# Two transformer layers on eight cores: passes folded out of VectorE, two down pieces multiplied back by it, idle products and new orders

### Which function is being tuned?

```python
x = x + attn0(layernorm(x), ctx)                 # softmax over 128 keys, scale 16 ** -0.5
def quant_w(w, idx):                             # int4 blocks of 16 along the input
    s = max(max(abs(w_block)) / 7.0, 1e-8); return round(clip(w_block / s, -8, 7)) * s
A, g = quant_act(layernorm(x), ri_in)            # fp8 blocks, g from the greatest magnitude of all
h = silu(A @ quant_w(w_gate).T * g) * (A @ quant_w(w_up).T * g)
Am, gm = quant_act(h, ri_mid)                    # needs the greatest |h|, and columns of h in another order
x = x + Am @ quant_w(w_down).T * gm
x = x + attn1(layernorm(x), ctx, mask)
x = x + layernorm(x) @ dequant(packed).T + bias
```

### What does the change do?

No product is changed but for folding. What it does:

- **Scale and sign folded away.** The queries are multiplied by minus the scale when they are copied out, so `minima` (one reduce) replaces `greatest` and `negated`. The absolute values are divided by 7 by ScalarE, and the floor 1e-8 is in the second magnitude pass, so `piece_scale` is gone for all nine pieces.
- **Down pieces 7 and 8** are both multiplied back by VectorE (`scaled_back`), GpSimd keeps 0 to 6.
- **Residuals** 1 and 2 are added by TensorE, which multiplies X by the identity into the bank of the sum; the means are taken from that bank, and one copy brings X back.
- **Idle products** `window_idle` in the middle.
- **Loads.** The first query weights wait for `ctx`, the value weights are issued a quad later, at most three down gathers and two turned gathers are in flight, and the query and output weights of attention 1 wait for the last gathered set of h.
- **Orders** of all four compute engines and of GpSimd are new, and the two input banks are used in another order.

```diff
@@ SyncE
+                sp.wait_ge(S["ctx_loaded"], 16)
                 sp.dma_start(wq0, t["wq0"]).then_inc(S["wq0_loaded"], 16)
...
-                    sp.wait_ge(S["p_ready"], 4 * (k + 4))
+                    sp.wait_ge(S["p_ready"], 4 * (k + 5))
                     sp.dma_start(wv1[:, k], t["wv1"][:, k]).then_inc(S["wv1_loaded"], 16)
...
+                sp.wait_ge(h_gathered[0], 16 * KC)
                 sp.wait_ge(S["qp_psum"], 2)
                 load_query(0)
@@ GpSimd
+                    if k >= IN_FLIGHT:
+                        pool.wait_ge(down_loaded[k % IN_FLIGHT], 16 * (k // IN_FLIGHT))
...
-                piece_back(7)
                 rounded_hidden()
@@ TensorE
-                    if n:
+                    if n > BY_POOL:
+                        pe.wait_ge(S["scaled_back"], n - BY_POOL)
+                    elif n:
                         pe.wait_ge(S["piece_s_read"], n)
                     spread(scale_bank, 0, n).then_inc(S["piece_s_turned"], 1)
...
+                def window_idle(n):
+                    pe.wait_ge(S["qs_ready"], 1)
+                    keep_clock(BANK(6), n)
...
+                def residual():
+                    pe.wait_ge(S["piece_round"], N_PIECES)
+                    pe.wait_ge(S["x0_ready"], 1)
+                    pe.matmul(psY1, ident[:], X[:], start=True, stop=False)
...
+                pe.wait_ge(S["x1_ready"], 1)
+                pe.matmul(psY, ident[:], X[:], start=True, stop=False)
@@ ScalarE
-                    act.activation(sizes[0:rows, :, 0:w], weights_of(n), ACT.Abs).then_inc(S["sizes_ready"], 1)
+                    act.activation(sizes[0:rows, :, 0:w], weights_of(n), ACT.Abs, scale=1.0 / INT4_MAX).then_inc(S["sizes_ready"], 1)
...
-                                       bias=negm[:, n % 2, q:q + 1], scale=float(E0) ** -0.5).then_inc(S["p_ready"], 1)
+                                       bias=lowest[:, n % 2, q:q + 1], scale=-1.0).then_inc(S["p_ready"], 1)
...
+                act.activation(QT[:], by_k(BANK(4)), ACT.Copy, scale=-float(E0) ** -0.5).then_inc(S["qt_ready"], 1)
@@ VectorE
-                    dve.tensor_tensor(source_of(n), sizes[0:rows, 0, 0:w], sizes[0:rows, 1, 0:w], ALU.max).then_inc(S["mags_done"], 1)
+                    dve.scalar_tensor_tensor(source_of(n), sizes[0:rows, 0, 0:w], LEAST, sizes[0:rows, 1, 0:w], ALU.max, ALU.max).then_inc(S["mags_done"], 1)
...
+                    dve.tensor_reduce(lowest[:, n % 2], psS(n).rearrange("p (q k) -> p q k", q=4), AX.X, ALU.min).then_inc(S["lowest_ready"], 1)
...
                 hidden(2)
+                greatest_hidden()
+                piece_max(7)
+                piece_inverse(7)
+                guard(1)
+                piece_max(8)
+                piece_inverse(8)
                 piece_round(7)
-                greatest_hidden()
-                piece_max(8)
-                piece_scale(8)
-                piece_inverse(8)
-                guard(1)
-                piece_round(8)
+                scaled_back(7)
                 quantised(2)
                 quantised(1)
-                last_back(8)
+                piece_round(8)
+                scaled_back(8)
                 quantised(0)
...
-                dve.tensor_tensor(X[:], psY1, X[:], ALU.add).then_inc(S["x1_ready"], 1)
-                dve.wait_ge(S["x1_ready"], 1)
-                moments(2)
+                moments(2, psY1)
                 centre(2)
+                dve.tensor_copy(X[:], psY1).then_inc(S["x1_ready"], 1)
```

250 lines of the change are left out of this document (113 added, 137 removed).

### What did one profiled run look like?

How to read it: one execution, slowest core, us unless ns; L and a number is a source line. 1 busy time by engine, 2 the same in 40 slices (tenths; PEclk the granted TensorE clock), 3 DMA queues, 4 the chain that set the end, 5 groups by cost and what they waited for, 6 DMA issues and landing times.

```text
span 266.1 us, 2691 instructions; the slowest of 8 cores (257.4 to 266.1 us)
## 1 busy us (share of the span) xinstructions
PE 214.5 (81%) x944; PEld 134.5 (51%) x944; DVE 144.4 (54%) x229; ACT 96.1 (36%) x143; POOL 104.7 (39%) x104
## 2 busy tenths in 40 slices
PE   5589969939997599798121589888889999999864
PEld 2485757638643599774111233443355545556431
DVE  3004955694989958689459995316344235321141
ACT  2046965456840648363400000213342323233100
POOL 4522673840763086408786260114432311311010
PEclk9599985868999799999855556999999999999999
DMA  6999697854003801100830195199940441340001
GB/s 180 300 292 327 206 259 199 203 145 158 0 1 39 318 0 42 39 0 30 307 107 10 62 344 227 21 269 250 360 207 20 158 159 25 133 160 0 0 0 39
DMA packets 9292, 37.20 MB, mean 140 GB/s; under 512 B 1360, under 2 KB 3424, under 8 KB 6848
## 3 DMA queue, kind: packets, MB, share of 16 engines
q1 hardware_dynamic: 6464, 26.43, 30.2%
q0 software_dynamic: 2816, 10.62, 14.0%
HBM read 36.06 MB, written 0.98 MB: 139 GB/s over the span
## 4 chain that ended last, share of the span: by engine, by line
PE 63%; DVE 22%; issue 7%; ACT 4%; DMA 3%; SPq 0%; ACTq 0%; DVEq 0%
PE ps L486 31%; PE ps L725 7%; PE ps L481 6%; PE ps L492 4%; DVE piece_small L1112 3%; DMA wkv<-in_wkv 3%; PE ps L595 3%; PE ps L553 3%; PE ps L603 3%; DVE act_area L1175 3%; PE ps L528 2%; PE ps L567 2%; DVE down_area L1123 2%; DVE piece_small L1117 2%; ACT piece_wide L872 2%
## 5 line engine op out<-in xcount | busy, mean ns | idle before, releaser
L334 POOL TENSOR_TENSOR up_area<-up_area,SCL 128x512 f32<-128x512 f32 (+1 forms) x24 | 27.7, 1184 | 24.6 <-ACT up_area L884 13.5
L486 PE MATMUL ps<-wo,a 128*128 128x512 f32 x64 | 28.9, 595 | 0.8 <-ACT a L853 0.8
L486 PE MATMUL ps<-AT,up_area 128*128 128x128 f32 x176 | 22.0, 287 | 1.3 <-ACT V L853 1.3
L352 POOL TENSOR_TENSOR AT<-wkv,maskT 128x512 f32<-128x512 f32 x8 | 10.1, 1266 | 31.9 <-ACT wkv L1041 26.6
L486 PEld LDWEIGHTS ps<-AT,up_area 128*128 128x128 f32 x176 | 21.5, 203 | 1.4 <-issue 1.4
L1207 DVE RECIPROCAL sums<-ps 128x4 f32<-128x4 f32 x8 | 1.5, 182 | 37.3 <-PE ps L603 37.3
L492 PE MATMUL ps<-idle 128*128 128x512 bf16 x56 | 17.3, 444 | 3.9 <-issue 2.2
L725 PE MATMUL ps<-down_area,AT 128*128 128x512 f32 (+1 forms) x24 | 17.3, 890 | 2.2 <-issue 2.2
L486 PEld LDWEIGHTS ps<-wo,a 128*128 128x128 f32 x64 | 11.5, 190 | 12.6 <-issue 12.5
L1137 DVE TENSOR_REDUCE mx<-ps 128x4 f32<-128x512 f32 x8 | 5.4, 681 | 23.0 <-PE ps L553 18.5
L344 POOL TENSOR_TENSOR weights<-attn_tokens,rope_q 128x512 f32<-128x512 f32 x8 | 10.8, 1355 | 17.9 <-ACT attn_tokens L908 17.9
(11 more groups left out here) (169 smaller groups left out, 448.9 us busy)
## 6 DMA issues: line engine op xcount, KB each, us to landing
wo<-in_wo SPq DMA_DIRECT2D x8, 1024.0 KB, 6.1
attn_area<-in_wq SPq DMA_DIRECT2D x5, 1024.0 KB, 15.8
wq<-in_wq SPq DMA_DIRECT2D x4, 1024.0 KB, 12.3
wv_area<-in_wv SPq DMA_DIRECT2D x4, 512.0 KB
attn_area<-in_wk SPq DMA_DIRECT2D x1, 2048.0 KB, 8.3
attn_area<-in_wo SPq DMA_DIRECT2D x1, 1024.0 KB, 4.8
wkv<-in_wkv SPq DMA_DIRECT2D x1, 512.0 KB, 7.9
h_transposed<-weights SPq DMA_DIRECT2D x2, 256.0 KB, 2.3
```

What stands on the lines that cost most here:

```text
L334: last = pool.tensor_tensor(weights_of(n)[:, r], weights_of(n)[:, r], SCL[0:rows, n % NS, 0:w], ALU.mult)
L352: pool.tensor_tensor(PM[s % 2].rearrange("p (j q) -> p j q", q=P), E[s % 2].rearrange("p (j q) -> p j q", q=P), maskT[:].unsqueeze(1).broa ...
L486: last = pe.matmul(out, lhs(k), rhs(k), start=first and k == 0, stop=final and k == n - 1)
```

### What were the times without the change?

| | |
|---|---|
| Runs | 268.95, 265.39, 268.15 us; median 268.15 |
| The profiled execution | 268.49 us, span of its slowest core (3) 266.1 us |
| Spans of its cores | 257.4 to 266.1 us |
| Busy | TensorE 81%, weight loads 51%, VectorE 54%, ScalarE 36%, GpSimd 39% |
| Chain that ended last | TensorE 63%, VectorE 22%, issue 7%, ScalarE 4%, DMA 3% |

### Did it help?

New time over old: 0.943, so faster.

| | before | after |
|---|---|---|
| Median of four runs each, taken together | 267.25 us | 255.23 us |
| Lowest to highest | 265.39 to 268.95 | 250.43 to 257.47 |
| The profiled execution, span of its slowest core | 268.49, 266.1 (core 3) | 250.43, 248.6 (core 5) |
| Mean span of the eight cores | 261.5 | 244.3 |

The ratio of the two medians is 0.955. That ratio is 0.943, with an interval of 0.930 to 0.955: faster.

A forecast was written before the change was run, and what follows sets the result against it. Ahead of a fixed, nearly gapless TensorE stretch, the chain keeps changing engine. Terms of 25.7 us take core 3 from 266.1 to 240.4; the slowest core at 241.5 plus 2.4 gives 244, range 238 to 258.

The forecast's parts named there:

- Start: Up to the first scores: keys and values land earlier without the query weights beside them; 1.8 us, between 0 and 3.
- rounding: Attention 0's quotient to `a_ready`: no multiply-back beside the rounding, values copied ahead of the turned input; 1.0 us, 0 to 2.
- norms: Both norms lose their addition on VectorE, and centring reads PSUM a little slower; net 0.3 us.
- Gates: `a_ready` to the last h: first products at the high clock, scale work off VectorE's list; 4.0 us, 1 to 5.5.
- second rival: Collisions move: magnitudes beside GpSimd's multiply-back of pieces 5 and 6 lose 5.0 us; one makes 249, two 254; chance 0.11.
- three signs: Forecast wrong if down products' clock is 0.5, a magnitude pass exceeds 3 us, or the stretch behind them grows over 96.
- Middle: Last h (H) to the down product's end: 48.8 to 37.3 us, a gain of 11.5, bounds 4.3 and 13.
- Attention 0: First scores to quotient: held pass gone, half the remote idle back, order costs 0.4; 7.1 us, between 4.9 and 9.3.
- the walk: Attention 0's new lists stepped through from the first scores: quad 3's exponentials at 14.9 us, the quotient at 37.8.
- third rival: Gathers come late in attention 0: ScalarE's absolute values of piece 1 wait; with the remote idle back 248 us; chance 0.07.
- Rival 4: Attention 1's loads, all started at H+19, decide if they get under about 135 GB/s: 274 us; chance of slower 0.05.
- Rival 1: Clock stays at half through the down products: the middle gives 4.3 us instead of 11.5, time 251; chance 0.20.

The follow-up runs named there:

- b2: Kernel before with only the folding: no negation or scale pass, floor in the second magnitude pass; median 264.1 us against 269.69 for the kernel before.
- d1: Changed kernel with all engines' lists of the kernel before up to attention 0's end; one execution 243.68 us, median 262.19.
- d2: Kernel before plus folding, piece 7 on VectorE, query and output loads behind the last gathered set; profiled 259.87 us, changed kernel 252.62; both medians 260.74.
- b3: Kernel before with only down piece 7 multiplied back by VectorE instead of GpSimd; median 264.82 us against 269.69, ratio 0.984 (0.947 to 1.021).
- a3: Changed kernel without SyncE's wait for the last gathered set ahead of the loads; median 271.37 us, shortest execution 260.82.
- a4: Changed kernel without the sixteen idle products of the middle; median 265.52 us beside 268.81 for the kernel before.
- b1: Changed kernel with four turned gathers issued together ahead of the down gathers, without the limit of two; median 257.82 us against 259.94 unaltered.
- b4: Changed kernel with ScalarE's absolute values back in their old place and the turned gathers freed; profiled 241.35 us, median 259.52 against 260.74 for the changed kernel.
- a1: Changed kernel with ScalarE's absolute values back behind the copies and piece 2's magnitudes behind the first reciprocal; 258.2 to 279.9 us, median 274.26.
- a2: Changed kernel with down piece 7 multiplied back by GpSimd again; median 269.9 us beside 268.81 for the kernel before.

### Why was the forecast right, and where it was not?

**Start, rounding, norms** came as forecast on core 3 (2.1 for 1.8, 1.1 for 1.0, 0.5 for 0.3). In the last stretch six of the other cores gained about 2, from 97.3 to 97.5 down to 95.3; why is open.

**Gates.** 3.7 for 4.0, but by two misses that cancel. The first products got the high clock (3.81, not the 3.5 I took), which gives 1.4 for 1.7. The collision of the second rival came too, in small: 1.9 us on every core, not 5.0, and with it one of the three signs by which I had called the forecast wrong, a magnitude pass over 3 us (3.07). VectorE works without a pause from 93.76 to the last h, so the 1.9 are lost in full, and what the new order saved there must be 4.2, not the 2.3 of the sum. The held pass began at 100.87, two us ahead of the end of GpSimd's run at 102.86, and ran its 1.1 behind it. The loss is what is left of the run, so a run's length is the upper bound and not the price. The Trainium skill ("SBUF — State Buffer", section "Who interferes with whom") says that a VectorE instruction with two SBUF inputs contends with a GpSimd instruction that reads SBUF, that `tensor_scalar` can contend with GpSimd in its two-port modes, and that `tensor_reduce` never does. By that, the reduce that took over the scale can't be held, and the magnitudes behind it still can. The traces agree with both: b2's reduce took 0.68 beside a run, and the magnitudes took 1.82 there and up to 3.94 in d1.

**Middle.** 10.4 for 11.5 on core 3. The steps hold: set 2 turned at H+9.3, `turn_hidden(2)` at H+23.4, piece 8 multiplied back by H+25.5, set 0 rounded by H+31.4. Missed is the claim that VectorE sets the end because TensorE would be done with two down products by H+32: the second ends at H+33.5, so the third begins about 1 later than set. The share of the loads was misread. Their wait makes the rounding of set 2 earlier by less than 1 us by itself (d2 beside b3, 13.1 and 13.9 after the last h), because the greatest value is turned too late in the old order, and the stage no shorter; in the new order it keeps some 4 us that would else be lost at set 0 (a3). What carries the stage are two things. Piece 7 on VectorE gives 5.5 (b3). The high clock in the first two down products gives about 5 more (7.2 and 5.1 us in b3, 3.7 and 3.7 now), of which the new order gives 2 back, since it begins the first of them 2.0 later. Without the idle products five of eight cores still have that clock (a4), so on these the products and turns moved into the waits are enough. No run takes the pieces of TensorE's new order apart.

**Attention 0** is the step that failed: "I walked the new lists with these durations ... the attention's quotient at 37.8", and the term of 7.1 with its lower bound of 4.9. Core 3 gave 4.7 and the mean core nothing. Quad 3's exponentials came where the walk had them, within 0.4, but that is luck: 2.12 us of it are the wait for the up gathers that the walk left out. The rest took 4.6 us more on core 3, and the quotient came 5.0 to 7.3 later than the walk in the means. Two things were not in the walk. One is the clock. Quad 3, whose lateness it did count (minima 9.5 after the first scores before, 12.7 now), leaves TensorE with pauses, behind which the clock is at half for 3.5 to 24 us, and in b1 the quotient goes from 38 to 47 us with that time. The other is GpSimd's limit of two turned gathers, with down gathers between, by which the projection waits up to 4.2 us on some cores, with piece 0's rounding and quad 6 queued behind. In the changed kernel ScalarE's order is the larger part: with the gathers free it costs 5.6 us (b1 to b4), while freeing the gathers under it gives 1.2 to 3.5 (b1). With ScalarE's old order the gathers cost 11.9 (a1 to b4). The third rival named only ScalarE's wait for the up gathers. With both causes taken away b4 gives 36.0, under the 37.8 of the walk, and d1 with the old lists 36.9: the folding's gain is real, and the new orders of attention 0 took it back. I had written that this edit costs nothing while the gathers end before GpSimd's first multiply-back; the consumer to look at was `turn_projection(0)`, which the new order had moved ahead.

**The slowest of eight.** I put it 1 us over the typical core; it was 4.3 over the mean (248.6 to 244.3). The spread is that of attention 0 and its clock. The forecast span of 241.5 fits the best core, not the slowest. That the range held the median is in part luck: its upper end of 258 was set by collisions and by a low clock in the down products, and what used it up was attention 0. Rival 4 did not come: the last stretch took 95.3 with the loads starting at 129, and DMA moved 289 GB/s from 129 to 150 us and 256 from 150 to 180. Its sum was wrong too: 17.4 MB in 99 us are 176 GB/s, so a rate below that would already have been late, not only one below 135. Rival 1 (clock at half in the down products) did not come, but a2 shows how close it was.

### What carries over to other kernels?

When an order is walked, write down for each moved instruction not only its engine's time but the latest of its inputs, the gathers too, and walk a second time with TensorE at half clock behind each place where it would pause. Here the walk at the high clock said 38, and the cores took 38 to 49. A limit on transfers in flight has to be held against the first consumer that needs all of them. Two edits, of which one alone made attention 0 longer (47.9) and the other a little shorter (41.6), gave 36.0 together: when undoing one thing only moves the wait, undo what it waits for next before the cause is dropped. And an earlier start is not yet a gain: compare both the start and the length of the product behind a wait, since d2 began its down products 2.5 us before the changed kernel and ended them 3.5 later.
